# A graph network's layer pair on 8 cores: new engine orders and PSUM tenants, two bias rows moved into the packed weights, and W1's transpose in two loads

## The diff under test

The lists of calls of all engines are permuted and the banks given to other tenants. `b2` and `b_msg`, which two transfers replicated over the partitions, become 128 columns each of the packed weights, so that `w2` and `layer1` grow by 64 KB each and the two transfers go; `message_sum` and `x_plus_b2` wait for these loads. W1's transpose is loaded in two halves, and the Gram matrix waits for the second half in its middle. The number of `keep_warm` products goes from 8 + 3 + 3 + 1 with 512 columns and 4 with 256 to 8 + 2 + 1 + 2 with 512. On GpSimd the helper of the layer norms is cut in two, a scale and a shift, called one after the other.

```diff
-W_COLS = {"w1t": HC * (P + 1), "w1": HC * P, "w2": HC * P, "msg": P, "conv1": P, "se": P, "hh": 3 * P, "conv2": TAPS * P,
+W_COLS = {"w1t": HC * (P + 1), "w1": HC * P, "b2": P, "w2": HC * P, "b_msg": P, "msg": P, "conv1": P, "se": P, "hh": 3 * P, "conv2": TAPS * P,
...
-LOADS = {"w1t": (W_AT["w1t"], W_AT["w1"]), "w1": (W_AT["w1"], W_AT["w2"]), "w2": (W_AT["w2"], W_AT["msg"]),
-         "layer1": (W_AT["msg"], W_AT["conv2"]), "conv2_a": (W_AT["conv2"], CONV2_MID), "conv2_b": (CONV2_MID, W_AT["ih"]),
+W1T_MID = W_AT["w1t"] + HC // 2 * (P + 1)
+LOADS = {"w1t_a": (W_AT["w1t"], W1T_MID), "w1t_b": (W1T_MID, W_AT["w1"]), "w1": (W_AT["w1"], W_AT["b2"]), "w2": (W_AT["b2"], W_AT["b_msg"]),
+         "layer1": (W_AT["b_msg"], W_AT["conv2"]), "conv2_a": (W_AT["conv2"], CONV2_MID), "conv2_b": (CONV2_MID, W_AT["ih"]),
          "ih": (W_AT["ih"], W_AT["tap_sums"])}
...
-LOADED = ["x0", "adj0", "w1t", "x1", "adj1", "w1", "x2", "adj2", "x3", "adj3", "w2", "layer1", "conv2_a", "conv2_b", "ih"]
+LOADED = ["x0", "adj0", "w1t_a", "w1t_b", "x1", "adj1", "w1", "x2", "adj2", "x3", "adj3", "w2", "layer1", "conv2_a", "conv2_b", "ih"]
...
-FIRST_BANK = (3, 5, 0, 1)
-SECOND_BANK = (2, 4, 6, 7)
-KEPT_BANK = (3, 2)
-SEED_BANK = (0, 0)
-MSG_BANK = (5, 0)
-DIST_BANK = (0, 4)
-NMP_BANK = (3, 0)
-P1_BANK = (4, 7)
-P0_P2_BANK = (3, 6)
-R_BANK = (5, 3)
-Z_BANK = (1, 5, 6)
-HN_BANK = (3, 6)
-IN_BANK = (4, 7)
-GRAM_BANK, BIAS_BANK = 1, 0
+FIRST_BANK = (3, 7, 2, 1)
+SECOND_BANK = (0, 6, 5, 4)
+KEPT_BANK = (3, 1)
+SEED_BANK = (7, 3)
+MSG_BANK = (2, 7)
+DIST_BANK = (5, 7)
+NMP_BANK = (4, 7)
+P1_BANK = (0, 3)
+P0_P2_BANK = (1, 2)
+R_BANK = (0, 7)
+Z_BANK = (6, 6, 4)
+HN_BANK = (2, 0)
+IN_BANK = (3, 5)
+GRAM_BANK, BIAS_BANK = 4, 5
...
-            load_weights("w1t")
+            load_weights("w1t_a")
+            load_weights("w1t_b")
...
-            sp.dma_start(b2_sb[:], b2.partition_broadcast(P)).then_inc(b2_loaded, 16)
...
-            sp.dma_start(b_msg_sb[:], b_msg.partition_broadcast(P)).then_inc(b_msg_loaded, 16)
...
-                pe.wait_ge(raw_ready["w1t"], 16)
+                pe.wait_ge(raw_ready["w1t_a"], 16)
                 for c in range(HC):
+                    if c == HC // 2:
+                        pe.wait_ge(raw_ready["w1t_b"], 16)
...
             bias_squares()
-            keep_warm(3)
+            keep_warm(2)
+            aggregate(0)
             gram_matrix()
-            aggregate(0)
-            keep_warm(3)
+            keep_warm(1)
             quadratic(0)
+            keep_warm(2)
+            mean_square(0)
             w1(0, 0)
+            aggregate(1)
             w1(0, 1)
-            aggregate(1)
-            keep_warm(1)
-            mean_square(0)
+            rms_rows(0)
+            w1(1, 0)
             quadratic(1)
-            w1(1, 0)
-            aggregate(2)
-            mean_square(1)
-            rms_rows(0)
-            w1(1, 1)
-            quadratic(2)
             w1(0, 2)
             w1(0, 3)
+            mean_square(1)
+            pe.wait_ge(b1_mean_sq_ready, 1)
+            aggregate(2)
+            w1(1, 1)
+            pe.wait_ge(gram_ready, 1)
             aggregate(3)
+            quadratic(2)
+            w1(2, 0)
+            rms_rows(1)
+            quadratic(3)
             mean_square(2)
-            rms_rows(1)
-            pe.wait_ge(b1_mean_sq_ready, 1)
-            w1(2, 0)
-            quadratic(3)
             w1(1, 2)
             w1(1, 3)
+            w1(2, 1)
+            mean_square(3)
+            w2(0, 0)
             rms_rows(2)
-            pe.wait_ge(gram_ready, 1)
+            w2(0, 1)
+            w1(2, 2)
+            w1(2, 3)
+            w2(1, 0)
+            rms_rows(3)
+            w2(1, 1)
             w1(3, 0)
-            mean_square(3)
             w1(3, 1)
-            w1(2, 1)
-            w2(0, 0)
-            rms_rows(3)
-            w2(0, 1)
-            w2(1, 0)
+            w1(3, 2)
+            w1(3, 3)
+            h2_by_features(0)
+            w2(2, 0)
             pe.wait_ge(x1_ready, 1)
             kept_by_features(0)
-            w1(2, 2)
-            w1(2, 3)
-            w1(3, 2)
-            w1(3, 3)
-            w2(1, 1)
-            keep_warm(4, conv1_ps(0))
-            h2_by_features(0)
+            w2(2, 1)
+            h2_by_features(1)
             kept_by_features(1)
-            w2(2, 0)
             pe.wait_ge(x1_ready, 2)
+            seeds(0)
+            pe.wait_ge(x1_ready, 3)
             messages(0)
-            w2(2, 1)
             conv1(0)
-            h2_by_features(1)
+            messages(1)
+            conv1(1)
             w2(3, 0)
-            pe.wait_ge(x1_ready, 3)
-            seeds(0)
+            seeds(1)
             w2(3, 1)
-            messages(1)
+            pe.wait_ge(c1_ready, 2)
+            z_of_h2(0)
+            h2_by_features(2)
+            pe.wait_ge(msg_sum_ready, 1)
+            n_of_h2(0)
+            pe.wait_ge(x1_ready, 4)
+            conv2_p0_tap(0, 0)
             pe.wait_ge(c1_ready, 1)
-            kept_by_features(2)
-            conv1(1)
+            conv2_p1_tap(0, 0)
...
-            pe.wait_ge(exp_ready, 2)
+            pe.wait_ge(nmp_lo_ready, 2)
+            r_of_h2(1)
+            pe.wait_ge(conv_sum_ready, 1)
+            kept_by_features(2)
+            pe.wait_ge(p1_ready, 2)
             n_of_nmp(0)
-            pe.wait_ge(msg_sum_ready, 2)
-            gather(1)
+            z_of_nmp(0)
             n_of_xc(0)
-            pe.wait_ge(nmp_lo_ready, 1)
-            r_of_h2(1)
-            z_of_nmp(0)
             r_of_nmp(1)
             z_of_xc(0)
+            pe.wait_ge(tanh_r_ready, 1)
+            n_of_h2(1)
             r_of_xc(1)
-            pe.wait_ge(p1_ready, 2)
+            pe.wait_ge(exp_ready, 1)
             n_of_nmp(1)
-            pe.wait_ge(tanh_r_ready, 1)
+            kept_by_features(3)
+            n_of_xc(1)
+            pe.wait_ge(tanh_z_ready, 1)
             z_of_h2(1)
-            n_of_xc(1)
+            pe.wait_ge(nmp_lo_ready, 1)
+            z_of_h2(2)
             z_of_nmp(1)
-            pe.wait_ge(conv_sum_ready, 2)
-            z_of_h2(2)
-            kept_by_features(3)
             z_of_nmp(2)
             z_of_xc(1)
...
             layernorm1_relu(0)
             gram_copy()
             layernorm1_relu(1)
+            inverse_rms_row(0)
             layernorm1_relu(2)
+            layernorm1_relu(3)
+            silu_of(0, 0)
             split_high("layer1")
-            layernorm1_relu(3)
-            inverse_rms_row(0)
-            silu_of(0, 0)
+            silu_of(0, 1)
+            silu_of(0, 2)
+            inverse_rms_row(1)
+            silu_of(0, 3)
             split_high("conv2_a")
-            silu_of(0, 1)
-            inverse_rms_row(1)
-            split_high("conv2_b")
-            split_high("ih")
-            inverse_rms_row(2)
-            silu_of(0, 2)
-            silu_of(0, 3)
             silu_of(1, 0)
             silu_of(1, 1)
             silu_of(1, 2)
             silu_of(1, 3)
+            inverse_rms_row(2)
+            split_high("conv2_b")
+            silu_of(2, 0)
             inverse_rms_row(3)
-            split_high("tap_sums")
-            silu_of(2, 0)
             silu_of(2, 1)
+            silu_of(2, 2)
             layernorm2_relu(0)
...
             tanh_n_of(0)
             tanh_z_of(0)
+            n_of_h2(1)
             tanh_r_of(1)
...
             layernorm1(0)
             epsilon_identity()
+            aggregated(0)
+            layernorm1(1)
+            gram_bias_of()
             bias_terms()
-            layernorm1(1)
-            derived_vectors()
-            aggregated(0)
+            quadratic(0)
+            mean_square_eps(0)
             layernorm1(2)
+            aggregated(1)
             layernorm1(3)
-            gram_bias_of()
-            quadratic(0)
-            aggregated(1)
-            mean_square_eps(0)
             quadratic(1)
-            aggregated(2)
-            split_low("layer1")
-            mean_square_eps(1)
             v_of(0, 0)
-            quadratic(2)
             v_of(0, 1)
             v_of(0, 2)
+            mean_square_eps(1)
+            aggregated(2)
             v_of(0, 3)
             aggregated(3)
+            quadratic(2)
+            split_low("layer1")
+            quadratic(3)
             mean_square_eps(2)
-            split_low("conv2_a", 0, 2)
-            split_low("conv2_a", 1, 2)
-            quadratic(3)
-            split_low("conv2_b", 1, 2)
-            split_low("conv2_b", 0, 2)
-            mean_square_eps(3)
             v_of(1, 0)
             v_of(1, 1)
             v_of(1, 2)
             v_of(1, 3)
-            sum_taps()
+            derived_vectors()
+            mean_square_eps(3)
+            split_low("conv2_a", 0, 2)
             residual1(0)
             v_of(2, 0)
+            v_of(2, 1)
             layernorm2(0)
-            split_low("tap_sums", 0, 2)
-            v_of(2, 1)
             v_of(2, 2)
```

(181 more changed lines are left out.)

104 lines of the change are left out of this document (21 added, 83 removed).

## The program it belongs to

```python
h = relu(layernorm(x))                       # x, adj: (64, 128, 128)
agg = epsilon * h + adj @ h                  # L0
h = silu(rmsnorm(agg @ W1 + b1, rms_weight)) # 128 -> 512
x = x + h @ W2 + b2                          # 512 -> 128
h = relu(layernorm(x))                       # L1
c = relu(bn1(conv1(h.T)))                    # 1 tap
x_conv = relu(bn2(conv2(c)) + h.T).T         # 17 taps, 128 channels
s = h @ w_se.T + b_se
A = exp(-(|s_n|^2 + |s_m|^2 - 2 s_n . s_m)) * adj
x_nmp = A @ relu(h @ w_msg.T + b_msg)
gi, gh = [x_conv, x_nmp] @ w_ih.T + b_ih, h @ w_hh.T + b_hh
r, z = sigmoid(gi_r + gh_r), sigmoid(gi_z + gh_z)
n = tanh(gi_n + r * gh_n)
out = x + (1 - z) * n + z * h
```

## Where the time went without the edit

| what | before |
|---|---|
| time, median of 3 | 83.24 us |
| the profiled execution's own time | 83.16 us |
| its span on the slowest core (of all cores) | 81.4 us (80.1 to 81.4) |
| TensorE (PE) busy | 73.4 us, 90% of the span |
| VectorE (DVE) busy | 52.5 us, 64% |
| ScalarE (ACT) busy | 44.2 us, 54% |
| chain that ended last, by engine | PE 64%; DVE 14%; DMA 7%; issue 6%; ACT 3% |

### Its profile

The page is one execution under the profiler, slowest core; times in us unless marked ns, Lnnn a source line. Parts: engine busy times, 40 slices in busy tenths (PEclk is TensorE's granted clock), DMA queues, the critical chain, the costliest instruction groups (busy, mean ns, idle before and its releaser), DMA issues.

```text
span 81.4 us, 1548 instructions; the slowest of 8 cores (80.1 to 81.4 us)
## 1 busy us (share of the span) xinstructions
PE 73.4 (90%) x480; PEld 66.1 (81%) x480; DVE 52.5 (64%) x159; ACT 44.2 (54%) x88; POOL 21.7 (27%) x39
## 2 busy tenths in 40 slices
PE   2996998999989699999999999999999999999900
PEld 2773986988879597889899998999999998788800
DVE  4750878499999999989760238200269407968980
ACT  4312144649937749695999999900023523554510
POOL 3074749632966060412320002500000052000000
PEclk9999999999999999999999999999999999999995
DMA  0979896991000000000000000000000000000303
GB/s 9 186 112 314 253 239 41 314 378 65 8 0 0 0 0 0 4 0 0 8 0 0 0 4 0 8 0 0 0 4 0 0 8 0 0 0 0 129 0 129
DMA packets 3032, 4.50 MB, mean 55 GB/s; under 512 B 464, under 2 KB 2000, under 8 KB 3024
## 3 DMA queue, kind: packets, MB, share of 16 engines
q1 hardware_dynamic: 2880, 4.39, 20.7%
q10 hardware_dynamic: 144, 0.01, 0.1%
HBM read 3.88 MB, written 0.52 MB: 54 GB/s over the span
## 4 chain that ended last, share of the span: by engine, by line
PE 64%; DVE 14%; DMA 7%; issue 6%; ACT 3%; DVEq 1%; SPq 1%
PE bank L333 13%; PE bank L337 12%; PE bank L334 12%; DMA w_raw<-lots 7%; PE bank L408 5%; PE bank L399 4%; DVE w_lo L946 3%; PE bank L359 3%; PE bank L447 2%; PE bank L454 2%; PE bank L462 2%; DVE v L997 2%; PE bank L416 2%; PE bank L372 2%; PE bank L423 1%
## 5 line engine op out<-in xcount | busy, mean ns | idle before, releaser
L333 PE MATMUL bank<-c_hi,w_hi 128*128 128x248 f32 (+3 forms) x52 | 15.3, 294 | 0.0
L337 PE MATMUL bank<-c_lo,w_hi 128*128 128x248 f32 (+3 forms) x52 | 14.8, 284 | 0.0
L334 PE MATMUL bank<-c_hi,w_lo 128*128 128x248 f32 (+3 forms) x52 | 14.8, 284 | 0.0
L333 PEld LDWEIGHTS bank<-c_hi,w_hi 128*128 128x128 f32 x52 | 9.8, 189 | 0.3 <-issue 0.2
L1222 POOL TENSOR_TENSOR rstd<-var,minus_half 128x2 f32<-128x2 f32 x8 | 6.1, 764 | 14.7 <-DVE var L965 11.5
L334 PEld LDWEIGHTS bank<-c_hi,w_lo 128*128 128x128 f32 x52 | 9.8, 189 | 0.1
L337 PEld LDWEIGHTS bank<-c_lo,w_hi 128*128 128x128 f32 x52 | 9.8, 189 | 0.0
L750 ACT ACTIVATE v<-v,vec 128x256 f32<-128x256 f32 x16 | 7.4, 501 | 4.1 <-DVE v L997 4.1
L345 PE MATMUL bank<-warm_x,warm_w 128*128 128x512 f32 (+1 forms) x19 | 7.9, 558 | 1.6 <-DVE warm_w L1109 1.6
L399 PE MATMUL bank<-agg,w_raw 128*128 128x256 f32 x32 | 8.5, 382 | 0.0
L408 PE MATMUL bank<-w_raw,v 128*128 128x128 f32 x64 | 8.3, 275 | 0.0
(11 more groups left out here) (123 smaller groups left out, 170.6 us busy)
## 6 DMA issues: line engine op xcount, KB each, us to landing
w_raw<-lots SPq DMA_DIRECT2D x2, 544.0 KB, 10.4
w_raw<-lots SPq DMA_DIRECT2D x2, 384.0 KB, 9.2
x_in<-lots SPq DMA_DIRECT2D x4, 128.0 KB, 5.8
adj_in<-lots SPq DMA_DIRECT2D x4, 128.0 KB, 5.6
w_raw<-lots SPq DMA_DIRECT2D x2, 256.0 KB, 6.0
w_raw<-lots SPq DMA_DIRECT2D x1, 258.0 KB, 6.1
out<-tanh_z SPq DMA_DIRECT2D x1, 256.0 KB, 2.0
out<-tanh_z SPq DMA_DIRECT2D x2, 128.0 KB, 1.8
```

The costliest lines, as they stand in the source:

```text
L333: nc.tensor.matmul(out_ps, part(w_hi, name, block_), hi, start=first, stop=False)
L334: nc.tensor.matmul(out_ps, part(w_lo, name, block_), hi, start=False, stop=False)
L337: return nc.tensor.matmul(out_ps, part(w_hi, name, block_), lo, start=False, stop=last)
```

## On the chip

Run time went down by 5.4%.

The kernel after the change takes 78.50 us, the median of 4 runs (78.36 to 80.09); beside it the kernel before took 82.91 us (82.58 to 83.43). The ratio is 0.9457, with a 95% interval from 0.9379 to 0.9534: faster by 4.4 us. The profiled execution took 78.36 us, and its slowest core's span is 76.6 us (75.9 to 76.6 over the cores; 80.1 to 81.4 before).

A forecast was written before the change was run, and what follows sets the result against it. A chain through TensorE, VectorE and the first load bounds the kernel until about 31 us, then TensorE. Terms 2.3 + 0.3 + 2.3 + 0.5 = 5.4 us, capped near 4, 3.0 net: 80.2 us, between 78.8 and 82.0 us.

The forecast's parts named there:

- The full stretch is bound by TensorE, so only its start counts.: From about 31 us TensorE has no gap (9.98 us busy in 10 us); only an earlier start shortens that part.
- The quadratic form starts 2.3 us earlier, near 11 us.: Head: aggregation of pair 0 and layer norms no longer precede the first quadratic form, at 13.32 us before; some 2.3 us.
- The half loads give 0.3 us.: Gram matrix: the first half of its 2.09 us product runs while the second half load lands; perhaps 0.3 us.
- The splits on the chain, 2.3 us: Low halves of the convolution's weights leave VectorE's list between 19.7 and 22.4 us; 1.24 and 1.07 us on the chain.
- the warm products, 0.5 us: The warm products at 30.30 us go from the chain; 0.47 us, entered as 0.5 us.
- The cap of 4 us: Between 8 and 31 us TensorE's useful work leaves only about 4 us of idle and warm time to remove.
- 1.0 us off for waits at the hand-over: New waits at the hand-over to the convolution may take part of the about 4 us, leaving 3.0 us net.
- The danger on the other side, a gap in the full stretch.: Late weights' low halves and group 1's late hidden gate product each open a gap exceeding the head's gains; 84.3 us.
- The tail is unchanged.: Behind the last product: last gate products keep their order, and the extra copy ahead of group 1's tanh fits a gap.

## Afterwards

### Why the prediction missed, and what made the kernel faster

The prediction was 80.2 us with a range of 78.8 to 82.0 us; measured were 78.50 us. The direction was right, the size was not: 4.4 us were gained where 3.0 were forecast, and the range's lower end lay 0.3 us too high.

**The main cause.** The new lists bring TensorE to its full stretch earlier. Its last group of W2 products begins at 33.15 us instead of 36.49 us, although 1.15 us of later work has been done ahead of it by then: together 4.5 us, the whole gain. What follows takes as long as before. From 5 us to the end of its last product TensorE is idle for 2.2 us before and 0.9 us after, on the slowest core of each profile; fewer warm products (products that nothing reads) and the pace of the real ones make up the rest, as told below. On the other seven cores the idle time falls from 2.3 to 3.4 us to 0.9 to 1.2 us.

This takes three parts of the lists together: the early quadratic form (the product from which the square mean is taken), the late weight splits, and TensorE's own order, which has ready products ahead of one that waits for another engine. Runs show that no part pays alone. On the kernel before, late splits alone gave 82.54 us, the new order of the lists' first part alone 84.00 us, both 83.25 us, against 82.6 us. With all lists in the new order up to the last W2 group, on the old banks and loads, the early start was there in full (33.52 us) but the kernel took 82.06 us, because TensorE then met the features and halves of pair 3 unfinished and stood 2.2 us. Reordering this hand-over to the convolution took 1.5 us more off (80.56 us). What is left to the kernel after is 1.8 us with an equal number of warm products; a new wait of 1.1 us in that order is a good part of it, and 0.6 us stay open, with the new banks never tried alone. And each part is needed: putting the early splits back into the kernel after cost 5.6 us (84.12 us), and putting back the old order of the first part 6.6 us (85.15 us; 2.2 us by the spans where the granted clock held, nearly all of the rest with the clock that fell in the new wait).

**The full stretch is bound by TensorE, so only its start counts.** Right for the work as it is, with a start somewhat later than said. TensorE is busy for 10.00 us of the 10 from 40 to 50 us, and the time from the last W2 group to the last product changed by the work moved across and no more (40.39 to 39.16 us, 1.15 us moved). The row that the prediction read covers 40 to 50 us alone: between 31 and 40 us the kernel before still had 0.3 us of idle time, and the kernel after has none. And an order can make this stretch longer: four of the five kernels with only a part of the new order took 1.2 to 3.0 us more for the same work.

**The quadratic form starts 2.3 us earlier, near 11 us.** The mechanism was right and the size too small: VectorE runs it at 9.63 us, 3.7 us earlier than on the slowest core of before, and 3.1 us earlier by the medians of the other cores. The Gram matrix was done at 8.54 us and not at 9.85 us, because its product took 1.03 us and not 2.09 us. The prediction took 2.09 us from one core as the price of the work. This core, the slowest of its eight, ran each pass of it at 0.42 us against 0.27 us after. Its Gram product and the aggregation behind it, and the same on another core of before:

```profile
7.76 2.09 PE L359 MATMUL bank<-w_raw 128*128 128x129 f32 x8 [0.67 <-DMA w_raw<-lots]
9.64 1.06 PE L372 MATMUL bank<-adj_eps,h 128*128 128x128 f32 x4
```

```profile
7.04 1.16 PE L359 MATMUL bank<-w_raw 128*128 128x129 f32 x8 [0.43 <-DMA w_raw<-lots]
8.04 0.61 PE L372 MATMUL bank<-adj_eps,h 128*128 128x128 f32 x4
```

On the timelines of the seven other cores the Gram product took 1.08 to 1.41 us. The granted clock reads 1.00 in all of these stretches. But four such aggregation products took 1.06 us at a granted clock of 0.50 and 0.61 us at 1.00, on two cores of the kernel after with the old order of its first part. By its pace the slowest core of before thus ran its products up to some 10 us as at the lower clock, which its row of the clock does not show; why this core did and the others did not stays open. Its span is 0.8 us above the next (81.4 us against 80.1 to 80.6 on the others). The early form alone gained nothing: with the new order of the lists' first part alone it ran at 9.98 us, and the kernel took 84.00 us.

**The half loads give 0.3 us.** Not shown: with the loads of before the kernel after took 79.10 us, 0.6 us more, but with intervals that overlap, and two of its four executions took 78.47 and 78.63 us, as the kernel after does. By the medians of the cores its last W2 group begins 0.1 us later.

**The splits on the chain, 2.3 us, and the warm products, 0.5 us, as terms of their own.** This is a step that failed. A share of the chain of waits was not a price that could be taken off by itself. Late splits alone moved the last W2 group 1.7 us forward by the medians of the cores, 1.4 us of it were lost behind that, and the time did not change. Put back into the kernel after, the early splits cost over twice their share. The six warm products that went cost 0.3 us together when put back, hardly more than the noise.

**The cap of 4 us, and 1.0 us off for waits at the hand-over.** This is the step that made the number wrong. The cap was idle and warm time before 31 us; the rows bear it out for the core that they are from (1.22 us idle and 2.54 us of warm products between 8 and 31 us). But the slow pace of this core counted in it as work that stays. Behind 5 us idle time fell by 1.3 us and the warm products' busy time from 4.54 to 2.87 us, by 1.7 us, and 1.6 us more came from the busy time of the real products (69.95 - 4.54 = 65.41 us before, 66.67 - 2.87 = 63.80 us after), 1.1 us of that the Gram matrix. The deduction of 1.0 us for new waits stood on no row, and none came: in the kernel after TensorE has no listed wait behind 13.06 us. The worry itself was sound, as the kernels with only a part of the new order show (1.1 to 2.2 us of waits there). But the order of the change as it stands in the diff has nine taps of group 0 ahead of pair 3's features, where the order of before has three. The six more are 18 passes of 0.12 us, 2.2 us in all, and cover the 1.2 us for which TensorE stood at these features with the hand-over of before.

**The danger on the other side, a gap in the full stretch.** It did not open: the kernel after has none behind 13.06 us. That it was real shows in the kernel with the lists up to the last W2 group and a new hand-over, where TensorE stood 1.12 us for a low half of the weights at 46 us.

**The tail is unchanged.** Right: 4.52 us before and 4.29 us after from the last product's start to the end of the span. Group 1's hidden gate, now computed late, fitted in.

### What to carry to other kernels

When a kernel is bound by one engine in program order, look for what stands behind each wait in that engine's own list, not only for what is late. A product that is not ready holds up every ready one behind it, and time won ahead of such a place is given back there. So a reordering is judged as a whole, by landmarks on the bound engine (when does a certain group of work begin, and how long is the rest), not by adding up shares of the chain of waits. And take the price of an operation from several cores before you build a cap on it: here the slowest core was the odd one.

### What the runs showed of the hardware

A wait of TensorE early in the kernel cost more than itself where the clock fell. In the kernel after with the old head's order put back, the core that waited 1.9 us kept its granted clock at 1.00 and had a span of 78.8 us. The one that waited 2.7 us was granted 0.50 from the end of its wait at 12 us up to 20 us, and had 82.9 us. With the early weight splits put back, the profiled core waited 2.3 us until 24.5 us and was granted 0.69 from 24.5 to 26 us and 0.50 from 26 to 28 us; the seven others waited as long without such a fall, with spans of 81.4 to 82.2 us against its 82.3 us. In the other kernels with shorter waits, up to 1.8 us, the slices of the profiled core show no such fall.

The row of the granted clock did not show every slow stretch. In the kernel before three warm products took 1.63 us from 5.46 us on its slowest core and 0.94 us from 5.20 us on another, and the row reads 1.00 for both.

The engines' lists are kept strictly. The Trainium skill, "PSUM — Partial Sum Buffer", section "Engine vs sequencer instructions", says that the queues of ScalarE, VectorE and GpSimd are strictly first in, first out, and that products start and complete in program order on TensorE. The traces agree: with the new head alone TensorE stood 1.80 us at the transpose of the first residual (L423), and the eight passes of W1's products behind it, for which no wait is listed, began only at 28.4 us.
